# Small reductions of a linear-attention block, regrouped into column and row groups of TensorE

**Profiler page.** How to read it: one execution, slowest core, us unless ns; L and a number is a source line. 1 busy time by engine, 2 the same in 40 slices (tenths; PEclk the granted TensorE clock), 3 DMA queues, 4 the chain that set the end, 5 groups by cost and what they waited for, 6 DMA issues and landing times.

```text
span 778.1 us, 9817 instructions; the slowest of 8 cores (775.8 to 778.1 us)
## 1 busy us (share of the span) xinstructions
PE 754.2 (97%) x3856; PEld 344.9 (44%) x3856; DVE 266.1 (34%) x322; ACT 211.2 (27%) x293; POOL 24.4 (3%) x34
## 2 busy tenths in 40 slices
PE   3889999999999999999999999999999999999997
PEld 1345555554433344444444444444444444444443
DVE  2445545234446689822301302203103103013013
ACT  1234435344555533332031030130120220220210
POOL 4000000000000000000000000000000000000000
PEclk9899999999999999999999999999999999999999
DMA  8998003094300033330024150033420051603014
GB/s 115 152 165 118 1 1 109 9 179 140 109 1 1 1 55 56 54 55 1 1 40 68 17 92 1 1 54 55 61 48 0 1 80 29 108 38 153 28 55 162
DMA packets 30219, 46.88 MB, mean 60 GB/s; under 512 B 1488, under 2 KB 17872, under 8 KB 30176
## 3 DMA queue, kind: packets, MB, share of 16 engines
q0 software_dynamic: 23280, 29.46, 25.4%
q1 hardware_dynamic: 6896, 16.80, 6.0%
HBM read 67.33 MB, written 8.39 MB: 97 GB/s over the span
## 4 chain that ended last, share of the span: by engine, by line
PE 92%; DMA 5%; DVE 1%; POOL 1%; issue 1%; ACT 0%; DVEq 0%; ACTq 0%; POOLq 0%
PE PA L170 30%; PE PB L170 21%; PE PD L170 20%; PE PC L170 17%; DMA xst<-xT 5%; PE PB L349 1%; PE PC L312 1%; PE PC L259 1%; DVE M_bf L768 0%; PE PB L323 0%; ACT q_c L554 0%; POOL wk_bf L955 0%; POOL wv_bf L955 0%; POOL xst L955 0%; DVE u L695 0%
## 5 line engine op out<-in xcount | busy, mean ns | idle before, releaser
L170 PE MATMUL PB<-u,qt_sb 128*128 128x512 bf16 x512 | 115.7, 379 | 0.0
L170 PE MATMUL PA<-u,qt_sb 128*128 128x512 bf16 x512 | 115.7, 379 | 0.0
L170 PE MATMUL PC<-wq_bf,qt_sb 128*128 128x512 bf16 x512 | 115.7, 379 | 0.0
L170 PE MATMUL PD<-wq_bf,qt_sb 128*128 128x512 bf16 x512 | 115.7, 379 | 0.0
L682 ACT ACTIVATE wq_bf<-PB,b_sb 128x1024 bf16<-128x1024 f32 x32 | 35.6, 1113 | 265.9 <-PE PB L170 265.9
L942 DVE TENSOR_TENSOR x_sb<-x_sb,PC 128x1024 f32<-128x1024 f32 x24 | 29.3, 1222 | 200.1 <-PE PC L170 200.1
L170 PEld LDWEIGHTS PB<-u,qt_sb 128*128 128x128 bf16 x512 | 50.2, 98 | 60.3
L170 PEld LDWEIGHTS PA<-u,qt_sb 128*128 128x128 bf16 x512 | 50.2, 98 | 60.3
L170 PEld LDWEIGHTS PD<-wq_bf,qt_sb 128*128 128x128 bf16 x512 | 50.0, 98 | 60.5
L170 PEld LDWEIGHTS PC<-wq_bf,qt_sb 128*128 128x128 bf16 x512 | 50.0, 98 | 60.5
L170 PE MATMUL PA<-u,wk_bf 128*128 128x512 bf16 x256 | 59.9, 392 | 4.1 <-DVE u L845 4.1
(11 more groups left out here) (97 smaller groups left out, 531.7 us busy)
## 6 DMA issues: line engine op xcount, KB each, us to landing
qt_sb<-w POOLq DMA_DIRECT2D x16, 1024.0 KB, 10.2
x_sb<-xT SPq DMA_DIRECT2D x4, 2048.0 KB, 10.6
outT<-ostg SPq DMA_DIRECT2D x16, 512.0 KB, 2.7
xst<-xT POOLq DMA_DIRECT2D x3, 1024.0 KB, 30.5
wk_bf<-wqkvT POOLq DMA_DIRECT2D x2, 1024.0 KB, 19.4
wv_bf<-wqkvT POOLq DMA_DIRECT2D x2, 1024.0 KB, 32.7
wq_bf<-wqkvT POOLq DMA_DIRECT2D x1, 2048.0 KB, 43.9
woutT_bf<-woutT POOLq DMA_DIRECT2D x1, 2048.0 KB, 16.9
```

What stands on the lines that cost most here:

```text
L170: return t.matmul(out, lhsT, rhs, start=k == 0, stop=k == n - 1)
```

**Old kernel.**

- Time, median of 3 runs: 779.77 us (778.42 to 780.6)
- The profiled execution: its own time: 780.45 us
- its span on the slowest core: 778.1 us
- TensorE (PE) busy: 754.2 us, 97%, 3856 matmuls
- VectorE (DVE) busy: 266.1 us, 34%
- ScalarE (ACT) busy: 211.2 us, 27%
- granted TensorE clock, mean of each core: 0.994 to 0.996

**Task.**

```python
def _feature_map(x, rf):
    proj = einsum('bhnd,fd->bhnf', x, rf) / sqrt(64)
    norm = linalg.norm(x, axis=-1, keepdims=True)
    return exp(proj - norm)
def attn(x):                                   # 16 heads of 64
    q, k, v = heads(x @ w_qkv.T)
    q_prime, k_prime = _feature_map(q, rf), _feature_map(k, rf)
    kv = einsum('bhnf,bhnd->bhfd', k_prime, v)
    normalizer = einsum('bhnf,bhf->bhn', q_prime, k_prime.sum(axis=2))
    out = einsum('bhnf,bhfd->bhnd', q_prime, kv) / (normalizer[..., None] + 1e-6)
    return merge(out) @ w_out.T + b_out
def ffn(x):
    return relu(x @ W1 + b1) @ W2 + b2         # 1024 -> 4096 -> 1024
x = x + attn(layernorm(x))
x = x + ffn(layernorm(x))                      # mean and variance over 1024
```

**Patch.** The sums that a matmul forms for few outputs are placed in four groups of 32 columns of TensorE's array (output partitions 0, 32, 64, 96), in the order group by group, so that neighbours use different groups. For LayerNorm this gives partial sums of x and of its squares in one bank; ScalarE copies them as bf16, VectorE takes the rest that the rounding left, and four full matmuls against averaging matrices put mean and mean square on all partitions (the very first block keeps the old way). Query norms and denominators have eight matmuls of 32 columns in place of eight of 16. The expansions read 32 rows each, in four row groups. The reciprocal moves from VectorE to ScalarE as exp(-ln), the squares of LayerNorm 2 too (but for its first block), and places in the lists move with them.

```diff
+            def sums(x, x2):
+                for i, src in enumerate((x, x2)):
+                    for k in range(8):
+                        a, g = divmod(k, 4)
+                        m = t.matmul(D0[32 * g:32 * g + 32, :], sel[i][:], src(k),
+                                     start=i == 0 and a == 0, stop=i == 1 and a == 1)
+                return m
+            def averages(n):
+                t.wait_ge(S["act_hi"], n)
+                t.wait_ge(S["dve_lo"], n)
+                for i, bank in enumerate((D0, D1)):
+                    t.matmul(bank, avg[i][:], part[0][:], start=True, stop=False)
+                    m = t.matmul(bank, avg[i][:], part[1][:], start=False, stop=True)
+                    m.then_inc(S["pe_avg" if i == 0 else "pe_avq"], 1)
...
-            def ln1_sum(c):
+            def ln1_sums(c):
                 t.wait_ge(S[f"d_x{c}"], 16)
...
-                for dc in range(8):
-                    i = mm(D0, ones[:], blk(xst[c % 2], dc), dc, 8)
-                i.then_inc(S["pe_sum"], 1)
-            def ln1_ssq(c):
                 t.wait_ge(S["dve_xsq"], 2 * c + 2)
+                sums(lambda k: blk(xst[c % 2], k), lambda k: piece(U, c, k)).then_inc(S["pe_st"], 1)
+            def ln1_averages(c):
...
-                for dc in range(8):
-                    i = mm(D1, ones[:], piece(U, c, dc), dc, 8)
-                i.then_inc(S["pe_ssq"], 1)
+                averages(c)
...
                 for j in range(8):
-                    i = mm(D0[0:16, :], obkb[:, 16 * j:16 * (j + 1)], blk(sqb, j), j, 8)
+                    a, g = divmod(j, 4)
+                    i = mm(D0[32 * g:32 * g + 32, :], obqb[:, 32 * a:32 * a + 32], blk(sqb, j), a, 2)
...
                 for p in range(8):
-                    i = mm(D1[0:16, :], scols[:, 16 * p:16 * (p + 1)], piece(qt, c, p), p, 8)
+                    a, g = divmod(p, 4)
+                    i = mm(D1[32 * g:32 * g + 32, :], scols[:, 32 * p:32 * (p + 1)],
+                           piece(qt, c, p), a, 2)
...
-                t.matmul(EXP[p % 2], expfb[:, p * 128:(p + 1) * 128], rRb[c % 2][:], start=True,
-                         stop=True).then_inc(S["pe_ex"], 1)
+                rows = slice(32 * (p % 4), 32 * (p % 4) + 32)
+                t.matmul(EXP[p % 2], expfb[rows, p * 128:(p + 1) * 128], rRb[c % 2][rows, :],
+                         start=True, stop=True).then_inc(S["pe_ex"], 1)
...
                     if c == 0 and k == 3:
-                        ln1_sum(1)
-                        ln1_ssq(1)
+                        ln1_sums(1)
+                    if c == 0 and k == 5:
+                        ln1_averages(1)
...
-                    if s == 6 and 1 <= j <= 4:
-                        expand(3, 2 * (j - 1))
-                        expand(3, 2 * (j - 1) + 1)
+                    if s == 5 and j in (5, 7):
+                        expand(3, j - 5)
+                        expand(3, j - 4)
+                    if s == 6 and 1 <= j <= 2:
+                        expand(3, 2 * j + 2)
+                        expand(3, 2 * j + 3)
                     if s >= 5:
                         if j == 1:
-                            ln2_sum(s - 5)
+                            ln2_sums(s - 5)
                         elif j == 3:
-                            ln2_ssq(s - 5)
+                            ln2_averages(s - 5)
...
+            def sums_copy(n):
+                s.wait_ge(S["pe_st"], n)
+                s.copy(out=part[0][:], in_=D0).then_inc(S["act_hi"], 1)
...
+            def reciprocal(c, step):
+                if step == 0:
+                    s.wait_ge(S["dve_den"], c + 1)
+                    s.activation(out=rD[:], in_=rD[:], func=AF.Ln).then_inc(S["act_rl"], 1)
+                else:
...
+                    s.activation(out=rRb[c % 2][:], in_=rD[:], func=AF.Exp,
+                                 scale=cst[:, 6:7]).then_inc(S["act_rr"], 1)
...
+            def sums_rest(n):
+                v.wait_ge(S["pe_st"], n)
+                v.wait_ge(S["act_hi"], n)
+                v.tensor_sub(part[1][:], D0, part[0][:]).then_inc(S["dve_lo"], 1)
...
             x_square(1)
             key_exponent(0, 1)
+            sums_rest(1)
             mean_square(1)
             variance(1)
             center(1)
             key_exponent(0, 2)
             scale(1)
```

More of the change, by code:

```diff
@@ L27 @@
 PE_SEMS = ("pe_sum", "pe_ssq", "pe_k", "pe_v", "pe_nk", "pe_kp", "pe_kv", "pe_ks", "pe_q", "pe_nq",
-           "pe_qp", "pe_den", "pe_ex", "pe_m", "pe_out", "pe_l2s", "pe_l2q", "pe_f1", "pe_f2")
+           "pe_qp", "pe_den", "pe_ex", "pe_m", "pe_out", "pe_f1", "pe_f2", "pe_st",
+           "pe_avg", "pe_avq")
 ACT_SEMS = ("act_mean", "act_lnv", "act_rstd", "act_k", "act_v", "act_nk", "act_nk2", "act_kp",
             "act_q", "act_qt", "act_e1", "act_e2", "act_e3", "act_sc", "act_kvb", "act_rr",
-            "act_xb", "act_l2m", "act_l2v", "act_l2r", "act_h")
+            "act_xb", "act_l2m", "act_l2v", "act_l2r", "act_h", "act_hi",
+            "act_msq", "act_l2s", "act_l2q", "act_rl")
 DVE_SEMS = ("dve_init", "dve_zero", "dve_xsq", "dve_msq", "dve_var", "dve_sub", "dve_u", "dve_ksq",
-            "dve_kpre", "dve_kvs", "dve_ssb", "dve_qsq", "dve_den", "dve_rec", "dve_qn", "dve_m",
-            "dve_x2", "dve_l2q", "dve_l2m", "dve_l2v", "dve_l2s", "dve_u2", "dve_acc", "dve_o")
-DMA_SEMS = ("d_bias", "d_x0a", "d_x0b", "d_wka", "d_wkb", "d_obk", "d_rf", "d_wva", "d_wvb", "d_x1", "d_x2",
+            "dve_kpre", "dve_kvs", "dve_ssb", "dve_qsq", "dve_den", "dve_qn", "dve_m",
+            "dve_x2", "dve_l2q", "dve_l2v", "dve_l2s", "dve_u2", "dve_acc", "dve_o", "dve_lo")
+DMA_SEMS = ("d_bias", "d_x0a", "d_x0b", "d_wka", "d_wkb", "d_obk", "d_obq", "d_rf", "d_wva", "d_wvb", "d_x1", "d_x2",
             "d_x3", "d_expf", "d_wq", "d_wo", "d_xr0", "d_xr1", "d_xr2", "d_xr3", "d_w1a", "d_w1b",
@@ L49, in build_nc @@
     obk = nc.dram_tensor("obk", [128, 128], F32, kind="ExternalInput").ap()
-    expf_h = nc.dram_tensor("expf", [16, 1024], F32, kind="ExternalInput").ap()
+    expf_h = nc.dram_tensor("expf", [128, 1024], F32, kind="ExternalInput").ap()
+    obq_h = nc.dram_tensor("obq", [128, 64], F32, kind="ExternalInput").ap()
     bout_h = nc.dram_tensor("bout", [128, 8], F32, kind="ExternalInput").ap()
@@ L77, in build_nc @@
         onec = sbuf("onec_bf", [128, 8], BF16)
-        expfb = sbuf("expf_bf", [16, 1024], BF16)
+        sel = [sbuf(f"sel{i}", [128, 32], BF16) for i in range(2)]
+        avg = [sbuf(f"avg{i}", [128, 128], BF16) for i in range(2)]
+        part = [sbuf(f"part{i}", [128, C1], BF16) for i in range(2)]
+        expfb = sbuf("expf_bf", [128, 1024], BF16)
+        obqb = sbuf("obq_bf", [128, 64], BF16)
         kvs = sbuf("KV_sb", [128, 1024], F32)
@@ L81, in build_nc @@
         ssb = sbuf("s_sb", [128, 8], F32)
-        scols = sbuf("s_cols", [128, 144], BF16)
+        scols = sbuf("s_cols", [128, 256], BF16)
         nrmk = sbuf("nrmk", [128, 64], F32)
@@ L88, in build_nc @@
         msq = sbuf("msq", [128, C1], F32)
[L89 to L93, removed]
+        nq = sbuf("nq", [128, C1], F32)
+        rE = [sbuf(f"rE{i}", [128, C1], F32) for i in range(2)]
+        rD = sbuf("rD", [128, C1], F32)
+        rRb = [sbuf(f"rRb{i}", [128, C1], BF16) for i in range(2)]
         U = sbuf("u", [128, 8 * T], BF16)
@@ L163, in value_part @@
             return (k % 4, k // 4) if c == 0 else (k // 2, k % 2)
-        N_INIT = 8
+        N_TABLE = 15
+        N_INIT = 23
         def pe_prog(t):
@@ L300, in query_norms @@
                     t.wait_ge(S["act_e1"], c)
+                else:
+                    t.wait_ge(S["d_obq"], 16)
                 for j in range(8):
-                    i = mm(D0[0:16, :], obkb[:, 16 * j:16 * (j + 1)], blk(sqb, j), j, 8)
+                    a, g = divmod(j, 4)
+                    i = mm(D0[32 * g:32 * g + 32, :], obqb[:, 32 * a:32 * a + 32], blk(sqb, j), a, 2)
                 i.then_inc(S["pe_nq"], 1)
@@ L328, in denom @@
                 if c == 0:
-                    t.wait_ge(S["act_sc"], 2)
+                    t.wait_ge(S["act_sc"], 4)
                     t.wait_ge(S["dve_ssb"], NC1)
@@ L369, in out_group, with ln2_sums @@
                 i.then_inc(S["pe_out"], 1)
-            def ln2_sum(i):
+            def ln2_sums(i):
                 t.wait_ge(S["act_xb"], 8 * i + 8)
@@ L374, in ln2_sum, with ln2_averages @@
                     t.wait_ge(S["act_e1"], NC1)
+                    t.wait_ge(S["dve_l2q"], 2)
                 else:
[L376 to L382, removed]
+                    t.wait_ge(S["act_l2s"], i)
+                    t.wait_ge(S["act_l2q"], 8 * i)
+                sums(lambda k: blk(xb2[i % 2], k), lambda k: piece(U, i, k)).then_inc(S["pe_st"], 1)
+            def ln2_averages(i):
                 if i == 0:
@@ L386, in ln2_ssq @@
                     t.wait_ge(S["dve_l2v"], i)
-                for j in range(8):
-                    m = mm(D1, ones[:], piece(U, i, j), j, 8)
```

(174 more changed lines are left out.)

**Forecast.** The prediction took TensorE to bound the kernel: 23 to 30 us off LayerNorm blocks, norms, denominators and expansions, less 5 to 6 us of new waits, gave 760 us, range 750 to 771.

**After the run.** New time over old: 0.9846, so faster.

The changed kernel takes 767.75 us (767.41 to 768.74, 4 runs) against 780.18 us in the same comparison: ratio 0.9846, 95% interval 0.9827 to 0.9865, a gain of 12.4 us. The forecast was 760 us. Three executions in which one die ran at a lower clock, at 832.91 to 905.55 us, are left out of every time and ratio in this document.

A forecast was written before the change was run, and what follows sets the result against it.

The forecast's parts named there:

- The direction: Whole kernel: the change makes it faster, chance 0.92; within 0.3% 0.03, slower 0.05.
- TensorE as the bound: Whole kernel: TensorE is busy 97% of the span, with almost no waits in its chain after the first 30 us.
- LayerNorm blocks at 1.9 to 2.3 us: Seven LayerNorm blocks: each falls from 3.8 us to 1.9, or 2.3 with slower overlap; 10 to 13 us saved.
- Norms and denominators 10 to 11 us: Query norms and denominators, 7.6 us each: a quarter or somewhat more remains, 10 to 11 us gained.
- the guess that weight loads would not prevent the overlap: Grouped matmuls: 128 narrow loads and matmuls of key sums pass in 3.8 us, so weight loading would not prevent overlap.
- pairs in different row groups and banks may save 3 to 6: Expansions, 9.6 us on TensorE: pairs in different row groups and banks may save 3 to 6 us.
- 5 to 6 in all: First chunk: wait for block 1's squares grows to 2.4 us, later averages add 2.5 to 3.5 us of wait.
- Later blocks have slack: LayerNorm blocks after the first chunk: they have slack, and VectorE loses its 1.7 us reciprocals.

**Why the forecast had the direction right and the gain too large.**

The main cause of the measured 12.4 us: matmuls with 32 output columns, spread over the four column groups of TensorE, run at the same time, and TensorE bounds this kernel. A set of eight went from 1.73 to 0.44 us, and with the same 32 columns all in one group it stayed at 1.74 us and the kernel at 779.75. Over eight sets of norms and denominators that is 8 x 1.29 = 10.3 us, with 1.9 us from expansions 12.2. This part of the change alone on the old kernel, with its reciprocals on ScalarE and its earlier expansions, measured 767.08 us, all of the net gain.

The LayerNorm part also became cheaper, 3.46 to 1.84 us a block, 9.7 us over six blocks (6 x 1.62), and gave it all back. Most went in the seventh, the second chunk's block in the first stage: with that block alone put back to its old form the kernel took 760.9 us, 6.8 us less.

Point by point:

- The direction, and TensorE as the bound: right.
- LayerNorm blocks at 1.9 to 2.3 us: 1.84, against 3.46 before, start to start, where the forecast had read 3.8 from busy time. Over seven blocks that is 11.3 us, within the forecast's 10 to 13. Norms and denominators 10 to 11 us: 10.3. Both right, and the guess that weight loads would not prevent the overlap was borne out.
- Expansions, "pairs in different row groups and banks may save 3 to 6": too much. TensorE's time for them went from 9.6 to 7.7 us, 1.9. Of the 16 pairs 11 passed in about 0.32 us; in the other five the second matmul started later. In the traces that is about when VectorE had finished reading the bank that it writes; no run tried it.
- "5 to 6 in all" of new waits in the first chunk: the waits were named rightly and sized rightly. On the slowest core TensorE waits 4.9 us for x and its squares where it waited 2.6 before, and 2.1 + 0.5 us more at the end of the chunk, 5.0 us of new wait.
- What the forecast put at nothing is the work behind these waits. TensorE's granted clock fell to its lower level there, 0.50 of 2.4 GHz: behind the first wait the sums took 1.83 us instead of 0.98 and the next 16 matmuls 5.21 instead of 3.62, behind the second 16 matmuls took 5.30 instead of 3.62, together 4.1 us. With 20 matmuls put into the first wait, whose results are not used, the clock stayed at 1.00 behind it and the kernel took 765.95 us, so the idle time was what lowered it. That the second fall has the same cause was not tried.
- "Later blocks have slack": not quite. Averages waited for the rounded rest four times, 1.3 us together. In the last LayerNorm block the averages stand four feed-forward groups later; VectorE finished scaling only then, its first feed-forward addition began at 352.51 us and TensorE waited 1.1 us for it:

```profile
352.51 1.22 DVE L1017 TENSOR_TENSOR x_sb<-x_sb,PC 128x1024 f32<-128x1024 f32 x1
...
353.87 3.61 PE L178 MATMUL PC<-wq_bf,qt_sb 128*128 128x512 bf16 x16 [1.09 <-DVE x_sb L1017]
```

The sum from the traces: 11.3 + 10.3 + 1.9 = 23.5 us taken off, where the forecast had 23 to 30, and 5.0 + 4.1 + 1.3 + 1.1 = 11.5 us given back, where it had 5 to 6. That leaves 12.0 us, against 11.9 between the two spans and 12.4 between the medians. The forecast of 760 us was close for the savings and had half of the losses; that the time still came out between its 750 and 771 us is owed to the width of that range. What the reciprocals and the squares of LayerNorm 2 did by moving to ScalarE was not tried alone; none of TensorE's waits before names them.

**What to carry to other kernels.**

Matmuls with few outputs are worth spreading over TensorE's column groups where TensorE is the bound: with four groups a set of eight passed 3.9 times as fast here. Price the intermediate steps that this adds (a copy, a subtraction for the rest, a second round of matmuls) not only by their length but by where the last of them ends: in the one place where TensorE had no other work ready, they cost 6.8 us, about as much as four blocks gained. In such a place keep the longer form that can start on data already there, as plain sums of x could while the squares were still being made.

**What the runs showed of the hardware that I had not expected.**

- The order of matmuls in different column groups did not matter. In a run that changed only this order, with two (norms) or four (sums) of the same group standing together, a set took 0.44 us and 16 sums 1.01, against 0.44 and 0.98 with neighbours in different groups. The Trainium skill, "TensorE: Matmul & The Clock Gate", section "The mechanism", calls matmuls strictly first in, first out, in start and end. If a matmul that waits for its predecessor in the same group held back those of other groups too, the set would have become longer; it did not. The measured times speak for groups that go on independently, at least over such short stretches. Which matmul started when the traces do not tell, and how far the independence reaches was not tried.
- Four column groups gave 1.73 / 0.44 = 3.9. The Trainium skill, "TensorE: Matmul & The Clock Gate", section "Measured speedup vs the span model", has 2.38 for three; this case, in sets of eight that follow other matmuls directly, shows more for each group.
- A wait can cost more than itself: behind 4.9 us of idle TensorE its granted clock read 0.50 of 2.4 GHz for 5.1 us, behind 2.1 and 0.5 us in close succession 0.54 for 3.4 us, while a wait of 2.14 us at the same place in the kernel before left it at 1.00. The length of the wait alone does not tell: on one core of the run with 32 columns in one group the clock read 0.67 for 5.1 us behind a wait of 2.40 us, and on one core of the changed kernel it stayed at 1.00 behind 2.17 us.
